# Chunk ends of the GCN and GAT overflow passes split in two parts, the late part of a chunk beside the front part of the next

### What does this kernel compute?

```python
x = _layernorm(x + _L0_gnn_ref(...))   # GCN: h = x @ W; segment_sum(h[src] * norm, dst) + b
x = _layernorm(x + _L1_gnn_ref(...))   # GGNN: h = relu(x @ proj.T + b), then twice:
                                       #   trans = einsum('nh,tdh->tnd', h, edge_W[l])
                                       #   h = relu(gru(segment_sum(trans[type, src], dst), h));  h @ out_w.T + b
x = _layernorm(x + _L2_gnn_ref(...))   # GAT: 8 heads, softmax weights, residual, layer norm * gamma + beta
x = _layernorm(x + _L3_gnn_ref(...))   # MPNN: relu([x[src], e, g] @ Wm1.T + b) @ Wm2.T, mean, update
```

### Which lines change?

`aggregate` calls parts of the two stages: a front for chunk 0, then for each further chunk a method that holds the late part of the chunk ahead and the front of its own, then a late part for the last. Without `rest` nothing differs. In the GCN end the front goes up to the copy of the normed rows into `X`, and the late part turns them from `X`, projects, writes the hidden rows straight into `HB` and makes the eight products from there. VectorE no longer copies table tiles; ScalarE copies all seven, with the front's square root behind the second. In the GAT end the late part turns, multiplies, and adds the bias; that add stands on VectorE between the two norms of the next chunk. TensorE's loop over the chunks is written out, seven times, in these two passes. The transformer's products lie in PSUM banks 4 to 7 in the GCN pass and those of the chunk end in banks 0 to 3. Core of the diff:

```diff
                                 act.activation(G[:, s], G[:, s], ACT.Relu).then_inc(rows_ready, 1)
 
                         run.before(act)
-                        with act.Fori(0, NCH) as c:
-                            if attr:
-                                turns(act, to, c, items)
-                            run.scalar(act, c)
+                        if rest:
+                            run.scalar_front(act, 0)
+                            with act.Fori(1, NCH) as c:
+                                run.scalar(act, c)
+                            run.scalar_late(act, NCH - 1)
+                        else:
+                            with act.Fori(0, NCH) as c:
+                                if attr:
+                                    turns(act, to, c, items)
+                                run.scalar(act, c)
 
                     @block.gpsimd
                     def _(pool):
...
                                 passed(dve, tick)
                                 pick(s)
 
-                        with dve.Fori(0, NCH) as c:
+                        def chunk(c, end):
                             turns(dve, to, c, items)
                             t1 = dve.value_load(to[0:1, ds(c + 1, 1)], min_val=0, max_val=KCAP // sl)
                             dve.wait_ge(added, t1 * sl + sl)
                             dve.sem_inc(acc_ready, 1)
-                            run.vector(dve, c)
+                            end(dve, c)
                             dve.wait_ge(done, c + 1)
+
+                        if rest:
+                            chunk(0, run.vector_front)
+                            with dve.Fori(1, NCH) as c:
+                                chunk(c, run.vector)
+                            run.vector_late(dve, NCH - 1)
+                        else:
+                            with dve.Fori(0, NCH) as c:
+                                chunk(c, run.vector)
 
                     @block.tensor
                     def _(pe):
...
                                     mm = pe.matmul(wp[s % 2], G[:, s, c, :], OH[:, s % 2, c, :], start=c == 0, stop=c == GC - 1)
                                 mm.then_inc(product, 1)
 
-                        with pe.Fori(0, NCH) as c:
+                        def chunk(c, end):
                             turns(pe, to, c, items)
                             pe.wait_ge(acc_ready, c + 1)
-                            run.tensor(pe, c)
+                            end(pe, c)
                             pe.wait_ge(done, c + 1)
+
+                        if rest:
+                            for c in range(NCH):
+                                chunk(c, run.tensor if c else run.tensor_front)
+                            run.tensor_late(pe, NCH - 1)
+                        else:
+                            with pe.Fori(0, NCH) as c:
+                                chunk(c, run.tensor)
 
 
         def block_pass(name, recd=None):
...
 
         HW_ = CW // 2
 
-        def transformer(ctx, name, l, PS, hs):
+        def transformer(ctx, name, l, PS, node_tile, bank=0):
 
             tb = sb(ctx, f"{name}_tb", [P, 2, T * D])
-            pp = [PS[:, 2 * s:2 * s + 2] for s in range(2)]
+            pp = [PS[:, bank + 2 * s:bank + 2 * s + 2] for s in range(2)]
             tprod, = sems(name, "tprod")
             copied = sems(name, "tcopied0 tcopied1")
             stored = sems(name, "stored0 stored1")
...
                         s = t % 2
                         pe.wait_ge(copied[s], c * per[s] + t // 2 + 1)
                         for a in range(2):
-                            mm = pe.matmul(pp[s][:, a, :], hs[:, t * P:(t + 1) * P], W(W_EDGE + 8 * l + 4 * a, 4),
+                            mm = pe.matmul(pp[s][:, a, :], node_tile(c, t), W(W_EDGE + 8 * l + 4 * a, 4),
                                            start=True, stop=True)
                         mm.then_inc(tprod, 1)
...
                         if s == 0:
                             self.tile(act, c, t, act.copy)
                         act.wait_ge(copied[s], c * per[s] + t // 2 + 2)
-                        act.dma_start(rows_d[ds(c * TC + t, 1)].rearrange("a p f -> (a p) f"), tb[:, s, :]
-                                      ).then_inc(stored[s], 16)
+                        self.store(act, c, t)
+
+                def store(self, act, c, t):
+                    s = t % 2
+                    act.dma_start(rows_d[ds(c * TC + t, 1)].rearrange("a p f -> (a p) f"), tb[:, s, :]).then_inc(stored[s], 16)
+
+                def scalar_alone(self, act, c, t):
+                    s = t % 2
+                    self.tile(act, c, t, act.copy)
+                    act.wait_ge(copied[s], c * per[s] + t // 2 + 2)
+                    self.store(act, c, t)
 
                 def sync(self, sp):
                     for s in range(2):
...
         def gcn_end(ctx, name, PS, buf, st, acc_ready, done):
 
             st_, r, sq, xT = buf
-            hs = sq
-            ap_, tp, hp = banks(PS, 0), banks(PS, 2), PS[:, 4:6, 0:HW_]
-            staged, turned, nchain, var_ready, rooted, normed, xturned, xcopied, hprod, hready, kept = sems(
-                name, "staged turned nchain var_ready rooted normed xturned xcopied hprod hready kept")
-            table = transformer(ctx, name, 0, PS, hs)
+            ap_, tp, hp = banks(PS, 0), banks(PS, 2), PS[:, 2:4, 0:HW_]
+            staged, turned, nchain, var_ready, rooted, normed, xturned, xcopied, hprod, hready = sems(
+                name, "staged turned nchain var_ready rooted normed xturned xcopied hprod hready")
+            table = transformer(ctx, name, 0, PS, lambda m, t: HB[:, m * CW + t * P:m * CW + (t + 1) * P], bank=4)
 
             class GcnEnd(Stage):
                 before, sync = table.before, table.sync
 
-                def scalar(self, act, c):
+                def scalar_front(self, act, c):
                     act.wait_ge(acc_ready, c + 1)
                     act.copy(st_, acc[:, ds(c * CW, CW)]).then_inc(staged, 1)
                     root(act, st, var_ready, rooted, c, 1, 0)
-                    act.wait_ge(xturned, c + 1)
+                    act.sem_inc(done, 1)
+
+                def hidden(self, act, m):
+                    act.wait_ge(xturned, m + 1)
                     act.copy(xT, tp).then_inc(xcopied, 1)
-                    act.wait_ge(hprod, c + 1)
-                    act.activation(hs.rearrange("p (a n) -> p a n", a=2), hp, ACT.Relu,
+                    act.wait_ge(hprod, m + 1)
+                    act.activation(HB[:, ds(m * CW, CW)].rearrange("p (a n) -> p a n", a=2), hp, ACT.Relu,
                                    bias=bcol[:, C_PROJ:C_PROJ + 1]).then_inc(hready, 1)
-                    table.scalar(act, c)
-                    act.wait_ge(kept, c + 1)
+
+                def scalar(self, act, c):
+                    m = c - 1
+                    act.wait_ge(acc_ready, c + 1)
+                    act.copy(st_, acc[:, ds(c * CW, CW)]).then_inc(staged, 1)
+                    self.hidden(act, m)
+                    for t in range(TC):
+                        table.scalar_alone(act, m, t)
+                        if t == 1:
+                            root(act, st, var_ready, rooted, c, 1, 0)
                     act.sem_inc(done, 1)
 
-                def tensor(self, pe, c):
+                def scalar_late(self, act, m):
+                    self.hidden(act, m)
+                    for t in range(TC):
+                        table.scalar_alone(act, m, t)
+
+                def tensor_front(self, pe, c):
                     pe.wait_ge(staged, c + 1)
                     turn_tiles(pe, ap_, st_).then_inc(turned, 1)
-                    pe.wait_ge(normed, c + 1)
-                    turn_tiles(pe, tp, r).then_inc(xturned, 1)
-                    pe.wait_ge(xcopied, c + 1)
+
+                def turn_late(self, pe, m):
+                    pe.wait_ge(normed, m + 1)
+                    for t in range(TC):
+                        mm = pe.transpose(tp[:, t * P:(t + 1) * P], X[:, m * CW + t * P:m * CW + (t + 1) * P], ident[:])
+                    mm.then_inc(xturned, 1)
+
+                def project(self, pe, m):
+                    pe.wait_ge(xcopied, m + 1)
                     for a in range(2):
                         mm = pe.matmul(hp[:, a, :], W(W_PROJ), xT[:, a * HW_:(a + 1) * HW_], start=True, stop=True)
                     mm.then_inc(hprod, 1)
-                    pe.wait_ge(hready, c + 1)
-                    table.tensor(pe, c)
+                    pe.wait_ge(hready, m + 1)
+                    table.tensor(pe, m)
+
+                def tensor(self, pe, c):
+                    self.turn_late(pe, c - 1)
+                    self.tensor_front(pe, c)
+                    self.project(pe, c - 1)
+
+                def tensor_late(self, pe, m):
+                    self.turn_late(pe, m)
+                    self.project(pe, m)
 
                 def vector(self, dve, c):
```

(82 more changed lines are left out.)

### What did one profiled run look like?

One profiled execution on the slowest core, in us unless ns is written; L12 is line 12 of the kernel. 1 busy time (PEld: TensorE's weight loads), 2 busy tenths in 40 slices (PEclk: granted clock), 3 DMA queues, 4 the chain that ended last, 5 costly groups with the idle time before them and its releaser, 6 DMA issues. The chain is left out here.

```text
span 11156.3 us, 168161 instructions
## 1 busy us (share of the span) xinstructions
PE 6170.2 (55%) x61543; PEld 5314.1 (48%) x61544; DVE 5403.2 (48%) x7212; ACT 1478.6 (13%) x4112; POOL 4854.9 (44%) x5699
## 2 busy tenths in 40 slices
PE   4666659995433333343333333576899625554554
PEld 3333339994233233333333333575899624444444
DVE  7888878884311111121222222798888643323333
ACT  3666640000100000000000000121000011101111
POOL 1111100001277777767777777001000027777775
PEclk7777779997666666666666666555999857777777
DMA  1000032222222222222222121564322112222222
GB/s 45 0 0 0 0 50 81 85 82 88 81 66 65 53 65 66 65 71 53 52 52 52 52 52 52 190 258 181 107 93 91 60 44 71 78 79 78 78 78 72
DMA packets 323557, 804.89 MB, mean 72 GB/s; under 512 B 157650, under 2 KB 196348, under 8 KB 303772
## 3 DMA queue, kind: packets, MB, share of 16 engines
q1 hardware_dynamic: 148380, 429.92, 11.5%
q0 software_dynamic: 153216, 312.49, 10.8%
q10 hardware_dynamic: 21888, 61.54, 1.4%
HBM read 721.60 MB, written 81.99 MB: 72 GB/s over the span
## 5 line engine op out<-in xcount | busy, mean ns | idle before, releaser
L973 POOL DMA_INDIRECT ggnn_edges_G<-trans_d,ggnn_edges_rid x3136 | 2983.3, 951 | 1318.0 <-issue 955.6
L1077 PE MATMUL ggnn_edges_PS<-ggnn_edges_OH,ggnn_edges_G 128*128 128x128 f32 x6272 | 1177.3, 373 | 2323.9 <-DMA ggnn_edges_G<-trans_d,ggnn_edges_rid 2213.7
L1077 PEld LDWEIGHTS ggnn_edges_PS<-ggnn_edges_OH,ggnn_edges_G 128*128 128x128 f32 x6272 | 1137.0, 284 | 2368.8 <-issue 2368.8
L973 POOL DMA_INDIRECT mpnn_edges_G<-msg_d,mpnn_edges_rid x1568 | 1500.6, 957 | 741.2 <-issue 474.1
L1042 DVE TENSOR_TENSOR acc<-acc,ggnn_edges_PS 128x128 f32 x224 | 64.7, 289 | 2518.1 <-PE ggnn_edges_PS L1077 2518.1
L618 ACT ACTIVATE prep_OJF<-prep_OJ,prep_fld 128x98 bf16<-128x98 bf16 x3136 | 849.0, 362 | 575.2 <-DVE prep_OJ L674 575.2
L1061 PE MATMUL mpnn_edges_PS<-wt_late,mpnn_edges_at 128*128 128x256 f32 x1568 | 545.0, 521 | 681.0 <-DVE mpnn_edges_G L1029 338.4
L1061 PEld LDWEIGHTS mpnn_edges_PS<-wt_late,mpnn_edges_at 128*128 128x128 f32 x1568 | 414.7, 272 | 792.5 <-DVE mpnn_edges_G L1029 359.0
L822 PE MATMUL prep_PS<-prep_OJF,prep_OHr 128*128 128x490 bf16 x1582 | 582.5, 550 | 225.7 <-DVE prep_OHr L701 225.7
L1029 DVE TENSOR_TENSOR mpnn_edges_G<-mpnn_edges_G,mpnn_edges_PS 128x1792 f32<-128x1792 f32 x112 | 226.3, 2021 | 878.4 <-DMA mpnn_edges_G<-msg_d,mpnn_edges_rid 696.1
L1007 DVE SCALAR_TENSOR_TENSOR ggnn_edges_OH<-dstI,ggnn_edges_itm,ggnn_edges_PS 128x896 f32<-128x896 f32 x448 | 491.6, 1144 | 230.4 <-issue 164.7
(11 more groups left out here) (449 smaller groups left out, 10511.7 us busy)
## 6 DMA issues: line engine op xcount, KB each, us to landing
ba_rows<-slot_d SPq DMA_DIRECT2D x50, 3136.0 KB, 11.3
HB<-slot_d SPq DMA_DIRECT2D x50, 1568.0 KB
heads_rows<-slot_d SPq DMA_DIRECT2D x50, 1568.0 KB
ggnn_edges_G<-trans_d,ggnn_edges_rid POOLq DMA_INDIRECT x3136, 2.5
mpnn_edges_at<-in_edge_attr SPq DMA_DIRECT2D x112, 448.0 KB, 4.1
trans_d<-gcn_edges_tb ACTq DMA_DIRECT2D x49, 512.0 KB, 2.6
trans_d<-ggnn_edges_tb ACTq DMA_DIRECT2D x49, 512.0 KB, 3.0
mpnn_edges_G<-msg_d,mpnn_edges_rid POOLq DMA_INDIRECT x1568, 2.5
```

The lines of the kernel that those rows point to most:

```text
L973: pool.indirect_dma_start(G[:, s, c, :], None, table, bass.IndirectOffsetOnAxis(ap=rid[:, s, c:c + 1].bitcast(U32), axis=0)).then_inc(gath ...
L1077: mm = pe.matmul(wp[s % 2], G[:, s, c, :], OH[:, s % 2, c, :], start=c == 0, stop=c == GC - 1)
```

### How long did it take before?

| | us |
|---|---|
| median of 3 runs | 11153.66 (11150.8 to 11154.76) |
| profiled execution, its own time | 11158.11 |
| its span | 11156.3 |
| VectorE busy in the span | 5403.2 |
| TensorE busy in the span | 6170.2 |
| GCN pass, first and last copy of the sums (L1350, 7 times) | 2675.9 and 2922.0 |
| GAT pass, first and last copy of the sums (L1523, 7 times) | 8868.5 and 9064.9 |
| copy of the turned chunk (L1353, L1527), each | 0.906 |
| copy into X (L1550), each | 0.627 |
| copy of a table tile (L1315), ScalarE / VectorE, each | 1.012 / 1.225 |

### What happened to the run time?

The kernel now needs 1.2% less time.

The changed kernel took 11022.4 us, median of 4 runs (11020.2 to 11025.56), against 11152.23 us before on the same chip: ratio 0.9883 with a 95% interval of 0.9871 to 0.9894, so 130 us less (118 to 144). The profiled execution took 11021.82 us; its span is 11020.0 us.

The account below looks back on a forecast made before the run. The prediction took a chain of seven chunk ends in each overflow pass, not an engine, as the bound. Savings of 78 us (GCN) and 32 us (GAT), 110 us from 11153.7, gave 11044 us, range 11020 to 11075.

Parts of the forecast that it names:

- The main cause: Both overflow passes: seven chunk ends run one after another with one engine at work; fronts move beside late parts, saving 110 us.
- The GAT term: GAT pass: turn, copy, products and bias add (7.3 us) move under the next norm; 5.5 us a chunk, six times, 32 us.
- The GCN term: GCN pass: chunk c's front beside chunk c-1's late part, 28.5 us a chunk for 42; six save about 13 each, 78 us.
- The smaller sizes: GCN chunk: 3.95 us between chunks stay, front's transposes add about 0.8 us, ScalarE copying all tiles costs nothing.
- The other side: TensorE's written-out loops: 14 new code pieces delaying 8.5 us each return 119 us, giving 11163 us; slower by over 0.2%: 0.02.

### Why was the prediction right, and where its sum was short?

**The main cause, as forecast.** The passes were chains with one engine at work at a time, and the change lays the late part of one chunk (the turn back and the products behind it) beside the front of the next (the sums up to the norm). With everything of the change kept but the order put back to one part after the other, the kernel took 11149.7 us, against 11155.4 us for the kernel before in the same series (ratio 0.9996, 0.9986 to 1.0005); the change itself takes 11022.4 us against 11152.2. In the traces, each pass taken from VectorE's first add to its first instruction of the pass behind, the order alone is worth 92.0 us in the GCN pass (286.0 to 194.0) and 33.5 us in the GAT pass (216.9 to 183.3): 125.5 us. The two passes gained 131.4 us, as the rest of the change costs 2.5 us in the GCN pass (283.5 to 286.0) and saves 8.5 in the GAT pass (225.4 to 216.9). The forecast was 110 us, 78 and 32, and so 11044 us with a range of 11020 to 11075. The measured 11022.4 us lies 2.4 us above the lower end: both things that the sum left out, a table load and TensorE's clock, came on the side of the gain, and that the range still held is partly luck.

**The GAT term was right, but it was not the whole of that pass.** The sum took 7.3 us of turn, copy, products and add off the path and put the add (1.1) and the copy into X (0.7) back on it: 5.5 us a chunk, which makes 33 us for six, written as 32. The overlap measured 33.5. The pass gained 42.0. What the sum left out stood in the rows it used: each chunk opened with a table load of 1.28 us on ScalarE, ahead of the copy of the sums, on the path. With the first chunk taken out of the loop the load is made once, ahead of the first square root, and not again. The kernel before with nothing but the loops in the new form had 1 table load in the pass in place of 14, and the pass took 217.7 us in place of 225.4: 7.6 us. The Trainium skill, "ScalarE: Activation LUTs", What ACT_TABLE_LOAD costs, gives 1283 ns for the instruction and about 1380 ns more of drain for each switch; the trace agrees on the instruction (1283 ns in the mean of the seven ahead of that copy), while the pass gave back 1.27 us a chunk, so the second figure did not show on this path.

**The GCN term was too small by 11 us, and most of that is TensorE's clock.** The forecast for a chunk was 28.5 us in place of 42: 13.5 us saved, which it wrote as about 13, so that its own figures give 81 us and not 78. The chunk came to 26.0 us in place of 41.0, and the pass gained 89.4 us. The forecast carried over the durations of the late part from a trace in which TensorE stood idle for 1 us between the turn and the projection, and for 11 us before the turn. In the changed kernel the next chunk's transposes fill that 1 us, TensorE runs without a gap from the turn to the end of the projection, and the clock rises on the way: the granted clock of that stretch, as a share of 2.4 GHz, was 0.50 in each of the seven chunks before, the low level, and 0.57 to 0.69 in the six after. The projection takes 1.67 to 2.67 us in place of 3.35, and the first table tile comes 2.16 us after its wait began in every inner chunk, where it had been 2.23 or about 3.9. In the mean of six chunks the two steps got 1.9 us shorter, 11.5 us in all. The kernel before with only seven useless transposes put into that gap, and 11 us of idle still ahead of the turn, lost 11.1 us in the GCN pass (283.5 to 272.4). The last late part of the changed kernel, which has no front beside it, shows the same from the other side: 0.99 us of idle ahead of the projection, 3.36 us for it, 3.87 us of waiting for the first tile. The Trainium skill, "TensorE: Matmul & The Clock Gate", Part 1: The HAM clock gate, states that the clock has two levels, 1.2 and 2.4 GHz, set by how busy the engine has lately been; the trace fits that, one projection product taking 951 ns in the median before, with 0.50 granted, and 539 ns at the shortest after.

**The smaller sizes nearly cancel.** The forecast counted 0.8 us a chunk for the front's transposes ahead of the projection; from the turn to the projection it took 3.04 us in place of 2.75, so 0.3, which adds 3 us to the gain. It held that the tiles cost nothing on ScalarE alone: the two-buffer pace of the stores did stay (2.13 and 1.70 us between starts, 3.8 a pair), but the square root of the front stands ahead of the third tile, and from the first tile to the end of the last it took 13.4 us in the mean of the six inner chunks, against 12.7 before, 4.5 us over six. The time between chunks grew from 3.9 to 4.1 us, 1.3 us over six. With 81 and 11.5 that adds up to 89.7, where 89.4 was measured. The late part was read from one chunk, 23.8 us, of a pass whose chunks alternated between about 40.2 and 41.9 us; the mean is 1 us less, but that makes the chunk before and the chunk after shorter alike and does not change the gain.

**The other side did not come.** The forecast named a cost of 8.5 us for each of the 14 written-out pieces of TensorE's code as the strongest way to a slower kernel. Writing the loop out in the kernel before moved the GCN pass by 0.2 us over seven pieces, and did not lengthen the GAT pass.

**What stays open.** The GAT gain without the overlap is 8.5 us with the order put back and 7.6 us with the loops alone changed. Part of the 0.9 us between them is TensorE's speed: with the order put back the transposes of the sums, straight behind the products, took 0.99 to 1.19 us in four of the six inner chunks, and 1.73 us in every one of them with the loops alone changed. The rest was not traced. The trial in which TensorE worked through the norm gained nothing; TensorE then stood idle for 4.4 us before the turn, and the granted clock was 0.55 from there to the projection's end. That does not speak against the clock, and was settled by the trial that filled the later gap.

### What carries over to other kernels?

Where a pass is a chain over few chunks, each engine waiting in turn, the gain to expect from staggering it is the shorter of the two halves for every chunk but one, less what stays on the common path; in these two passes that came to 81 us by the forecast's own figures against 89.4 (TensorE's faster clock among them), and to 33 against 33.5. Read it from one chunk's timeline and check that chunk against the others, as they may alternate. Then look at what the new neighbours do to each other's durations: work that fills a gap on TensorE can speed up what follows it. And look for instructions that the loop repeats only because of how it is entered, such as a table load at the head of a loop: taking the first turn out of the loop removed it here (7.6 us) with no work moved.

### What did the runs show of the hardware?

Seven transposes whose results nobody reads, put into a wait of 1 us, made a 283.5 us pass 11.1 us shorter: the projection took 1.67 to 2.81 us in all seven chunks where it had taken 3.35, so the clock rose ahead of it or in its course. Transposes put earlier, 56 to a chunk with 4.37 us of idle behind them, gained nothing, although they ran at the high level themselves (273 ns each in the median, against 421).
